# Residual rows and expert sums written straight into the output, with padding slots that point to real rows

**Profiler page.** The page is one execution under the profiler, slowest core; times in us unless marked ns, Lnnn a source line. Parts: engine busy times, 40 slices in busy tenths (PEclk is TensorE's granted clock), DMA queues, the critical chain, the costliest instruction groups (busy, mean ns, idle before and its releaser), DMA issues.

```text
span 1294.3 us, 27562 instructions
## 1 busy us (share of the span) xinstructions
PE 1093.9 (85%) x8330; PEld 720.3 (56%) x8331; DVE 860.8 (67%) x2272; ACT 354.3 (27%) x658; POOL 387.5 (30%) x300
## 2 busy tenths in 40 slices
PE   3056899999999999999999996879899999999970
PEld 3045656755775576667666763535555555555530
DVE  7956888888888888898889764524444444444430
ACT  4313324332433243324333432111111111111110
POOL 1000122022212211221122111135455555555650
PEclk8557999999999999999999998989999999999995
DMA  7312133313331333133323349469998877878858
GB/s 242 97 33 67 53 113 138 125 66 117 133 133 66 117 125 137 70 117 116 124 85 125 126 169 407 162 137 189 226 171 134 127 127 132 131 129 132 129 91 268
DMA packets 234736, 174.47 MB, mean 135 GB/s; under 512 B 184434, under 2 KB 203250, under 8 KB 232388
## 3 DMA queue, kind: packets, MB, share of 16 engines
q1 hardware_dynamic: 218148, 128.53, 36.7%
q0 software_dynamic: 15504, 36.46, 14.1%
q10 hardware_dynamic: 1040, 8.91, 1.7%
HBM read 61.59 MB, written 88.12 MB: 116 GB/s over the span
## 4 chain that ended last, share of the span: by engine, by line
PE 51%; DVE 23%; issue 8%; ACT 3%; DMA 3%; SPq 2%; DVEq 1%; POOLq 0%; POOL 0%; ACTq 0%
PE bank L1068 10%; PE bank L1058 9%; PE bank L1059 9%; PE bank L1000 8%; PE bank L919 7%; PE bank L941 5%; DVE wexp L1249 3%; DVE wexp L1270 3%; DVE rows_in L1497 2%; DVE stat L1399 2%; DVE wexp L1229 1%; DVE gf L1277 1%; SPq L754 1%; PE bank L927 1%; DMA x_slots<-x3w,sl 1%
## 5 line engine op out<-in xcount | busy, mean ns | idle before, releaser
L919 PE MATMUL bank<-wexp 128*128 128x256 f16 (+2 forms) x3252 | 416.2, 287 | 30.7 <-DVE gf L1277 15.9
L919 PEld LDWEIGHTS bank<-wexp 128*128 128x128 f16 x3252 | 307.8, 99 | 117.7 <-DVE gf L1277 24.1
L1058 PE MATMUL bank<-wexp,rows_in 128*128 x852 | 256.0, 313 | 10.8 <-issue 4.9
L1059 PE MATMUL bank<-wexp,rows_in 128*128 x852 | 255.4, 313 | 0.0
L897 POOL DMA_INDIRECT sums<-x2w,rows_in x71 | 113.8, 1602 | 124.1 <-DMA sums<-x2w,rows_in 78.9
L1541 DVE SCALAR_TENSOR_TENSOR mixed<-bank,mixed 128x352 f32<-128x352 f32 x71 | 37.2, 525 | 165.3 <-ACT mixed L1206 133.2
L885 POOL TENSOR_TENSOR ex<-base,ld 128x8 f32<-128x8 f32 x71 | 120.5, 1697 | 77.6 <-DVE ld L1520 76.9
L1000 PE MATMUL bank<-wexp 128*128 128x512 f16 x495 | 112.5, 380 | 17.1 <-DVE wexp L1270 15.5
L1058 PEld LDWEIGHTS bank<-wexp,rows_in 128*128 128x128 f16 x852 | 83.2, 98 | 69.5 <-issue 30.3
L864 POOL DMA_INDIRECT x_slots<-x3w,sl x66 | 93.6, 1418 | 88.7 <-DVE sl L1320 44.5
L851 POOL TENSOR_TENSOR inv<-var,power 128x4 f32<-128x4 f32 x17 | 19.1, 1121 | 328.2 <-DVE var L1410 328.2
(11 more groups left out here) (243 smaller groups left out, 1356.8 us busy)
## 6 DMA issues: line engine op xcount, KB each, us to landing
w_halves<-rows_in SPq DMA_DIRECT2D x16, 704.0 KB
wexp<-w_halves ACTq DMA_DIRECT2D x1, 8704.0 KB
wexp<-w_halves SPq DMA_DIRECT2D x8, 1088.0 KB
h_tok<-tokens SPq DMA_DIRECT2D x16, 512.0 KB, 2.6
mixed<-h_tok SPq DMA_DIRECT2D x32, 256.0 KB
sums<-r_o SPq DMA_DIRECT2D x16, 512.0 KB, 2.8
out<-sums SPq DMA_DIRECT2D x16, 512.0 KB, 10.9
x_slots<-zrow SPq DMA_DIRECT2D x8, 792.0 KB, 12.4
```

What stands on the lines that cost most here:

```text
L919: last = MM(dst, stat_of(step, a), mov_of(step, b), start=(s_ == 0 and a + b == 0), stop=(s_ == len(steps) - 1 and a == 1))
L1058: MM(GB[:, 0:H], xT[b][:, a, c, :], wexp[:, u, o:o + H], start=s_, stop=e_)
L1059: last = MM(UB[:, 0:H], xT[b][:, a, c, :], wexp[:, u, o + H:o + 2 * H], start=s_, stop=e_)
```

**Timings so far.**

| what | value |
|---|---|
| time, median of 3 runs (lowest to highest) | 1297.93 us (1293.41 to 1303.63) |
| the profiled execution: its own time, its span | 1296.02 us, 1294.3 us |
| 200 to 780 us (chunk loop): TensorE busy, VectorE busy | 539.07 us, 489.98 us of 580 |
| 780 to 833 us (hand-over): TensorE busy, mean busy share of the DMA engines | 40.39 us of 53, 0.77 |
| 860 to 1255 us (expert loop): TensorE busy, VectorE busy | 385.51 us, 178.59 us of 395 |
| 1265 to 1294.3 us (copy): all compute engines busy, share of the DMA engines | 0, 0.85 |
| queue q1: packets, share of 16 engines' span | 218148, 36.7% |
| `x_slots<-zrow`, 8 stores of 792 KB: issue to landing | 12.4 us |
| `out<-sums`, 1 copy of 32 KB (16 rows): issue to landing | 2.1 us |
| `h_tok<-tokens`, 16 stores of 512 KB: issue to landing | 2.6 us |

**Task.**

```python
h = tokenizer(x, log_dt, B_ri, inv_A_real, A_imag)           # (16, 256, 512)
h = concatenate([cls_tok, h], axis=1)                        # (16, 257, 512)
h = h + gated_scan(layernorm(h))                             # attention stand-in
z = layernorm(h)
scores = softmax(z @ gate_w); topk_w, topk_idx = top_k(scores, 2)
routed = sum over the 2 chosen e of topk_w[e] * ((silu(z @ w_gate[e]) * (z @ w_up[e])) @ w_down[e])
shared = (silu(z @ sw_gate) * (z @ sw_up)) @ sw_down
out = h + routed + shared
```

**Change tried.**

`sums` is gone. Each chunk stores its residual rows in `out` itself, in two stores of 8 sequences; chunk 0 stores one class row. The expert results are added to `out`. At the end only the class row is copied, to the 15 other sequences. A padding slot now needs the number of a real row, and the rows of a tile must differ: VectorE and TensorE list, for each expert, the 128 seats of rows of chunk 1 that padding may name (`seats`, `seat`, `seated`, in body 2), and the list is stored four times over in `pads`. The zero stores behind the lists are split in two: the 2,048 bytes of values come from `zrow` as before, and the 64 bytes of gate values and row number are copied from `pads`, beginning at the place that the fill of the list asks for (`turn`). Body 2 is taken out of the hardware loop and unrolled.

```diff
@@ -126,7 +126,8 @@
-    rs_d = nc.dram_tensor("sums", [(TILES + 1 + ZT) * P, D], F32).ap()
+    out_rows = out.rearrange("b t d -> (b t) d")
+    pads_d = nc.dram_tensor("pads", [E, 4, P, 16], I32).ap()
@@ -323,13 +331,13 @@
-                nc.gpsimd.iota(tok[:], pattern=[[P, TILES]], base=0, channel_multiplier=1).then_inc(p_gp, 1)
-                nc.gpsimd.iota(zrow[:, 2 * D + 16:2 * D + 18].bitcast(I32), pattern=[[0, 1]], base=TILES * P, channel_multiplier=1).then_inc(p_gp, 1)
+                nc.gpsimd.iota(toki[:, 1:TILES], pattern=[[TC, NCH], [8 * (T + 1), 2]], base=1, channel_multiplier=0).then_inc(p_gp, 1)
+                nc.gpsimd.iota(qi[:], pattern=[[1, P]], base=0, channel_multiplier=0).then_inc(p_gp, 1)
...
-                nc.gpsimd.iota(zt[:, :, E], pattern=[[P, ZT]], base=(TILES + 1) * P, channel_multiplier=1).then_inc(p_gp, 1)
+                nc.gpsimd.iota(zt[:, :, E], pattern=[[P, ZT]], base=0, channel_multiplier=1).then_inc(p_gp, 1)
@@ -510,6 +518,22 @@
+
+                c16, crow = tokf[:, 8:9], tokf[:, 9:10]
+                ch.do(nc.vector.memset(tok[:, 0:1], 0))
+                ch.do(nc.vector.memset(pads[:], 0))
+                ch.do(nc.vector.tensor_copy(qrow[:], qi[:]))
+                ch.do(nc.vector.tensor_copy(tokf[:, 12:12 + TILES - 1], toki[:, 1:TILES]))
+                link(TS(tokf[:, 0:7], jn[:, 1:8], float(TC), None, ALU.mult))
+                link(TT(tokf[:, 0:7], pcol[:].broadcast_to([P, 7]), tokf[:, 0:7], ALU.is_ge))
+                link(nc.vector.tensor_reduce(c16, tokf[:, 0:7], AX.X, ALU.add))
+                link(STT(crow, c16, -float(TC), pcol[:], ALU.mult, ALU.add))
+                link(TS(crow, crow, 1.0, None, ALU.add))
+                for i in range(2):
+                    ch.do(TS(cab[:, i, 0:1], c16, 8.0 * i, None, ALU.add))
+                    link(nc.vector.tensor_copy(cab[:, i, 1:2], crow))
+                link(STT(crow, c16, float(T + 1 - TC), pcol[:], ALU.mult, ALU.add))
+                link(TS(tok[:, 1:TILES], tokf[:, 12:12 + TILES - 1], crow, None, ALU.add))
@@ -659,7 +688,7 @@
-        LOOP0, LOOP1 = 2, NCH - 2
+        LOOP0, LOOP1 = 3, NCH - 2
@@ -774,10 +807,14 @@
                         sp.wait_ge(c_ri, 1)
+                        sp.wait_ge(c_pw, 64)
                         for e in range(E):
+                            turn = sp.value_load(roti[0:1, e:e + 1], min_val=0, max_val=P - 1)
                             row = sp.value_load(runi[0:1, e:e + 1], min_val=0, max_val=ZERO - 3 * P)
-                            sp.dma_start(xs_d[bass.ds(row, 3 * P), :].bitcast(I32).rearrange("(i p) w -> p i w", p=P),
-                                         zrow[:].bitcast(I32).rearrange("p (o w) -> p o w", o=1).broadcast_to([P, 3, XW // 2])).then_inc(c_z, 16)
+                            sp.dma_start(xs_d[bass.ds(row, 3 * P), 2 * D:XW].bitcast(I32),
+                                         pads_d[e].rearrange("r q w -> (r q) w")[bass.ds(turn, 3 * P)]).then_inc(c_z, 16)
+                            sp.dma_start(xs_d[bass.ds(row, 3 * P), 0:2 * D].bitcast(I32).rearrange("(i p) w -> p i w", p=P),
+                                         zrow[:, 0:2 * D].bitcast(I32).rearrange("p (o w) -> p o w", o=1).broadcast_to([P, 3, D])).then_inc(c_z, 16)
                     if isinstance(k, int) and k == LAST:
@@ -789,14 +826,21 @@
                         sp.wait_ge(c_dev, (n + 1) * 2)
-                        r0 = rows_of(n)
-                        dst = rs_d[bass.ds(r0 * P, tiles(n) * P)].rearrange("(i p) d -> p i d", p=P)
-                        sp.dma_start(dst, r_o[:, 0:tiles(n), :]).then_inc(c_ro, 16)
+                        if isinstance(n, int) and n == 0:
+                            sp.dma_start(out[0:1, 0, :], r_o[0:1, 0, :]).then_inc(c_ro, 32)
+                        else:
+                            for i in range(2):
+                                dst = out[i * 8:(i + 1) * 8, bass.ds((n - 1) * TC + 1, TC), :]
+                                sp.dma_start(dst, r_o[:, i, :]).then_inc(c_ro, 16)
                     if htok(k + 2):
...
                         sp.dma_start(dst, hst[:].rearrange("p j t a -> p (j t a)")).then_inc(c_hst, 16)
+                    if isinstance(k, int) and k == 2:
+                        sp.wait_ge(c_pd, 1)
+                        for r in range(4):
+                            sp.dma_start(pads_d[:, r].rearrange("e q w -> q e w"), pads[:]).then_inc(c_pw, 16)
@@ -822,11 +866,8 @@
                     sp.wait_ge(d_ys[b], 16 * ((NSLOT + 1 - b) // 2))
-                sp.dma_start(out[:, 0, :], rs_d[0:1, :].broadcast_to([B, D])).then_inc(d_cl, 16)
-                for n in range(NCH):
-                    sp.dma_start(out[:, 1 + n * TC:1 + (n + 1) * TC, :],
-                                 rs_d[(1 + 2 * n) * P:(3 + 2 * n) * P].rearrange("(c t) d -> c t d", t=TC)).then_inc(d_cl, 16)
-                sp.wait_ge(d_cl, 16 * (NCH + 1))
+                sp.dma_start(out[1:B, 0, :], out[0:1, 0, :].broadcast_to([B - 1, D])).then_inc(d_cl, 16)
+                sp.wait_ge(d_cl, 16)
@@ -857,7 +898,7 @@
-                            gp.wait_ge(c_z, 16 * E)
+                            gp.wait_ge(c_z, 32 * E)
@@ -894,7 +935,7 @@
                         apart(gp, d_seg)
-                    nc.gpsimd.indirect_dma_start(out=rs_d, out_offset=bass.IndirectOffsetOnAxis(ap=ext[b][:, E:E + 1].bitcast(I32), axis=0),
+                    nc.gpsimd.indirect_dma_start(out=out_rows, out_offset=bass.IndirectOffsetOnAxis(ap=ext[b][:, E:E + 1].bitcast(I32), axis=0),
                                                  in_=yo[b % 2][:], in_offset=None, compute_op=ALU.add).then_inc(d_ys[b % 2], 16)
@@ -1044,6 +1085,12 @@
+                    if isinstance(k, int) and k == 2:
+                        for i in range(2):
+                            pe.wait_ge(c_qm, i + 1)
+                            for e in range(E):
+                                last = MM(BY[:, (i * E + e) * 2:(i * E + e) * 2 + 2], ohq[:, e, :], cab[:, i, :], start=True, stop=True)
+                            last.then_inc(c_qp, 1)
@@ -1305,6 +1352,8 @@
+                    if isinstance(n, int) and n == 1:
+                        link(nc.vector.tensor_copy(rb[:, 0, :], run[:]))
@@ -1318,6 +1367,35 @@
+
+                def seats():
+
+                    link(TT(rb[:, 1, :], run[:], rb[:, 0, :], ALU.subtract))
+                    for i in range(2):
+                        link(TT(pq[:, 0, i, :], rt[:, 2, i, :], rb[:, 0, :], ALU.subtract))
+                        ch.do(TS(pq[:, 1, i, :], pq[:, 0, i, :], pcol[:], P - 1.0 - i * P, ALU.subtract, ALU.add))
+                        link(STT(pq[:, 2, i, :], pq[:, 0, i, :], -1.0, rb[:, 1, :], ALU.mult, ALU.add))
+                    link(TS(pq[:, 2], pq[:, 2], float(P - 1 - TOK), None, ALU.add))
+                    ch.do(TT(pq[:, 2], pq[:, 2], pq[:, 1], ALU.subtract))
+                    link(TT(pq[:, 3], oh[:, 0], oh[:, 1], ALU.add))
+                    link(TT(pq[:, 2], pq[:, 2], pq[:, 3], ALU.mult))
+                    link(TT(pq[:, 1], pq[:, 1], pq[:, 2], ALU.add))
+                    seat(0)
+
+                def seat(i):
+
+                    at_least(v, c_qp, i)
+                    TT(ohq[:], qrow[:].rearrange("p (o q) -> p o q", o=1).broadcast_to([P, E, P]), pq[:, 1, i, :].rearrange("p (e o) -> p e o", o=1).broadcast_to([P, E, P]),
+                           ALU.is_equal).then_inc(c_qm, 1)
+
+                def seated():
+                    seat(1)
+                    v.wait_ge(c_qp, 2)
+                    sums = BY[:, 0:4 * E].rearrange("p (i e c) -> p i e c", i=2, c=2)
+                    ch.do(nc.vector.tensor_copy(pq[:, 0:2].rearrange("p i c e -> p i e c"), sums))
+                    ch.sync()
+                    link(TT(pq[:, 0], pq[:, 0], pq[:, 1], ALU.add))
+                    STT(pads[:, :, E], pq[:, 0, 0, :], float(T + 1), pq[:, 0, 1, :], ALU.mult, ALU.add).then_inc(c_pd, 1)
@@ -1439,7 +1517,14 @@
                         glow(k - 1, 5)
+                    if isinstance(k, int) and k == 2:
+                        seats()
                     if isinstance(k, int) and k == NCH:
+                        link(TT(used[:, 0, :], run[:], ecap[:], ALU.add))
+                        link(TT(cmp1[:, :, 0:TILES - 1], used[:, 0, :].rearrange("p (e o) -> p e o", o=1).broadcast_to([P, E, TILES - 1]),
+                                jf[:, 1:TILES].rearrange("p (o j) -> p o j", o=1).broadcast_to([P, E, TILES - 1]), ALU.is_ge))
+                        link(RED(used[:, 1, :], cmp1[:, :, 0:TILES - 1], AX.X, ALU.add))
+                        link(STT(roti[:], used[:, 1, :], -float(P), used[:, 0, :], ALU.mult, ALU.add))
                         nc.vector.tensor_copy(runi[:], run[:]).then_inc(c_ri, 1)
@@ -1498,6 +1583,8 @@
+                    if isinstance(k, int) and k == 2:
+                        seated()
```

(22 more changed lines are left out.)

**After the run.** The edit saved 1.7% of the run time.

The kernel after takes 1275.31 us (1273.89 to 1278.07), the kernel before 1296.74 us in the same comparison; the ratio is 0.983, 95% interval 0.9803 to 0.9856. The gain is 21 to 22 us. The profiled execution took 1274.7 us, its span is 1273.0 us, so the span is 21.3 us shorter.

The account below looks back on a forecast made before the run. VectorE and TensorE were taken as nearly full in the chunk loop, TensorE alone in the expert loop, only copies at the end. 25 us saved, 17.5 added: 1297.9 to about 1290, some hidden, so 1288 us, range 1276 to 1303.

Parts of the forecast that it names:

- 17.5 us were charged: Preparation, chunk pass 2 and hand-over: the added work together costs 17.5 us, against 25 saved.
- some 2 us taken to be hidden: Whole kernel: some added VectorE work should hide under TensorE, so 1288 us instead of about 1290.
- Three terms of 4 us: Preparation's VectorE instructions, late hx load after chunk pass 2, later zero-store landing at the hand-over: plus 4 us each.
- The end, 25 us saved: After the last expert sum: 28.5 us of only copies shrink to about 3 us for one copy, saving 25 us.
- The preparation, 4 us added: Preparation: some twenty small, mostly chained VectorE instructions of about 0.2 us, with no gap there, add 4 us.
- VectorE's work for the list of padding rows, 5.5 us: Chunk pass 2: ten chained instructions, two comparisons at 1.2 us and a read-back, all on VectorE, add 5.5 us.
- The late load of the next chunk, 4 us: Chunk pass 2: four stores of 64-byte pieces need 9 us ahead of the next hx load, making it 4 us late.
- 9.5 charged: Chunk pass 2: VectorE's list work, 5.5 us, and the late hx load, 4 us.
- The hand-over, 4 us: Hand-over: companion pieces and sixteen issues move the zero stores' landing to about 827, past the scatter at 823.64: plus 4 us.
- the 12 us: Hand-over: companions, 7 us more at 35 ns a packet, and sixteen issues move the landing from about 815 to about 827.
- The expert loop, no change: Expert loop: stays as it is, since the rows summed have the same size.

**Why the prediction was wrong: the saving was right, the additions were charged at least twice what they cost.**

The main cause of the outcome is that the copies at the end are gone. With them alone left out of the kernel before, the time fell from 1296.44 to 1269.72 us, ratio 0.9808; the whole change gives 1275.31 against 1296.74 us, 0.983. The forecast was 1288 us with 1276 as its lower end. It named the right way and put the most weight on less than 1%, where 1.7% came. What failed is the price of the added work: 17.5 us were charged, in the preparation, in chunk pass 2 and at the hand-over, less some 2 us taken to be hidden, and by the traces it cost about 8. Three terms of 4 us came to 0.9 us, to nothing and to nothing that shows, and one cost of 2.85 us, TensorE's wait, was not in the sum.

- *The end, 25 us saved.* Right. The stretch behind the last add went from 28.56 to 3.16 us, 25.4 less.
- *The preparation, 4 us added.* Mis-sized. The forecast took some twenty instructions of 0.2 us and VectorE to have no gap there. Fifteen were added, and they took 2.2 us: the unchained ones follow each other about every 0.08 us and only the chained ones take 0.2. And there was a gap: of the 2.2 us, VectorE's wait at the start of the main part took up 1.24 (it shrank from 1.61 to 0.37), so that 0.9 remained. Two runs with an unchanged preparation began the main part up to 0.5 us later than the kernel before, so that even the 0.9 is near the spread.
- *VectorE's work for the list of padding rows, 5.5 us.* Nearly right. With TensorE's part of the list left out, the two passes concerned took 92.1 us, against 87.5 with no list: 4.6 us, in which the list's stores and the late load are contained.
- *The late load of the next chunk, 4 us.* Did not come. The step was to price a 64-byte piece at the queue's mean of 35 ns and to let the load of the next chunk's rows stand behind the four stores of the list, 4,096 such pieces, for 9 us. The pieces took 9 ns each: the stores were issued within 2.3 us, and the last landed 4.5 us after the first issue. The load went out 9.7 us later than before, and the statistics that use it, 8.4 us later themselves, did not wait for it.
- *TensorE in the list.* Was not forecast. The forecast put the list's work on VectorE alone. TensorE stood for 2.90 us in front of the list's small matmuls until VectorE's second comparison was done, with the products of the next chunk behind them. With these matmuls taken out, the pass fell from 48.45 to 45.60 us, 2.85 less. So the list cost 7.3 us in all, for 9.5 charged; that the two are near is luck, since the late load did not come and TensorE's wait did.
- *The hand-over, 4 us.* Did not come, but narrowly. The forecast gave the zero stores 8.6 us between their landing at 815 us and the last scatter at 823.64, and let the companion pieces and eight more issues delay the landing by 12. The slack was right: the last zero store landed at 814.4 us, 9.3 before the scatter, and 7.2 before it in another run of that code. The step that failed is the 12 us. The 3,072 pieces took 11 ns each and not 35, 2.1 us over 16 engines instead of 7; the last six pairs of stores were issued 3.4 us apart, where single stores had gone out 1.7 apart. The last landed at 827.3 us, 12.9 later than before, of which 8.0 had arisen before the hand-over: 4.9 us of new delay. That left 1.9 us to the last scatter, which VectorE released again. In the kernel without TensorE's part of the list the slack was used up: the zero stores released the last scatter, some 0.7 us late. Holding back the start of the stores by 13.6 us in the kernel before (ratio 1.0005) says little on this, since the last of them landed only 1.0 us later.
- *The expert loop, no change.* Right as far as can be seen. The loop was 3.1 us shorter in the profile, but six profiled runs spread from 397.8 to 402.1 us, whether the adds go to the output or to the scratch tensor.

By the traces the additions thus cost about 8 us (0.9 and 7.3) and the copies 25.4, a net of 17. The hand-over and the expert loop were 3.9 us shorter together; that makes up nearly all of the 21.3 us by which the profiled spans differ. No run ascribes these 3.9 us to the change: over six kernels, not all with the same code there, the two stretches took 96.1 to 99.9 us and 397.8 to 402.1 us. By the medians the additions cost 5.6 us (1275.31 against 1269.72 with the copies alone left out), and the ratios put them lower still, at some 3 us; the intervals of about 3 us each way do not separate these figures.

What stays open is why the scatter of chunk 15 takes 11 to 13 us to land. The zero stores are excluded as the main cause: with none of them beside it, it took 12.07 us, against 12.34 and 13.30 with them. An 8.7 MB weight load that goes out at 772.29 us in the kernel after and lands 33.0 us later covers the same time, but no run took it away.

**What to carry to other kernels.**

A stretch in which only DMA runs was worth its full length here, and its price could be read from the timeline alone. Work added to a busy pass should be priced by which engine stands behind which: a small helper task can cost an engine the wait for its input, here 2.9 us for 0.7 us of matmuls. A price per piece should come from pieces of that size: the mean over all packets, 35 ns, was three to four times too high for 64 bytes. The landing time of a store that was issued into a full queue is no measure of how late that store may go out: a start 13.6 us later moved the last landing by 1.0 us. The slack is the time from the last landing to the start of what waits for it, and it has to be read again after the change, here 9.3 us before and 1.9 after.

**What the runs showed of the hardware.**

Small pieces were cheaper than the mean packet. While the four stores of the list ran, from 209.8 to 213.4 us of the kernel after, the queue shows (packets, MB, share of 16 engines)

```profile
q1 hardware_dynamic: 4160, 0.26, 64.5%
```

which is 9 ns a packet, against the mean of 35 ns that the page of the kernel before gives for all packets of q1. The 3,072 pieces of 64 bytes that were read and written in device memory at the hand-over took 11 ns each by the trace's packet records. A store of 1,024 pieces landed in 2.7 us, hardly longer than the final copy of 30 KB in 15 pieces (2.4 us). The Trainium skill, page "DMA: Bandwidth & Descriptors", section "Anatomy of one DMA", gives a fixed cost of about 2.0 us, whatever the size, for a transfer that GpSimd issues; these two were issued by SyncE and come near it, but how much of their time is fixed no run here shows.

TensorE's granted clock moved with the work before it and from run to run. In the kernel after, the windows around TensorE's wait of 2.90 us, which ends at 208.76, (us; busy us of PE, PEld, DVE, ACT and POOL; granted clock, DMA share, GB/s) are

```profile
204.00:208.00 4.00, 1.48 (x37) 1.08 (x35) 4.00 (x7) 2.53 (x4) 0.00 (x0) 1.00 0.01 4
208.00:212.00 4.00, 3.15 (x22) 2.22 (x23) 3.23 (x13) 0.00 (x0) 0.00 (x0) 0.64 0.28 32
212.00:216.00 4.00, 4.00 (x36) 3.45 (x35) 2.06 (x6) 0.69 (x2) 0.00 (x0) 0.93 0.97 184
```

The level fell from 2.4 GHz to 1.2 GHz for a time after the wait; in the kernel before it stayed at 1.00 in all these windows. With the list's matmuls taken out, it fell all the same, to 0.69 and 0.89 in the windows from 216 to 224 us, behind the wait of 2.42 us that ends at 217.82. Pass 1 shows what the level costs. From one `h_tok` store to the next, in the kernel after, then in the kernel without the list and in the kernel with TensorE out of the list:

```profile
115.61:153.97 38.36, 31.51 (x326) 23.05 (x325) 28.55 (x78) 12.07 (x25) 6.46 (x6) 0.94 0.23 71
```

```profile
114.90:156.76 41.86, 34.89 (x326) 23.75 (x325) 29.47 (x80) 12.29 (x25) 6.44 (x6) 0.85 0.21 65
116.45:158.32 41.87, 34.88 (x326) 23.71 (x325) 29.41 (x80) 12.29 (x25) 6.58 (x6) 0.85 0.21 65
```

The same 326 matmuls are busy for 3.4 us longer at a mean clock of 0.85 instead of 0.94, and the pass is 3.5 us longer. The last of the three has the same code as the kernel after up to the end of this pass, so the code of the pass does not make the difference; whether a build or a single run does cannot be told from one trace each. That the clock differs between runs of the same code is seen from 88 to 92 us, where three kernels still run the same instructions: it was 0.93, 0.89 and 0.50. The Trainium skill, page "TensorE: Matmul & The Clock Gate", section "Part 1: The HAM clock gate", says that the point of transition varies between runs of one kernel; these traces agree.
